# Semaphore waits held by the instruction behind them, on VectorE, ScalarE and GpSimd

### Which function is being tuned?

```python
x = _layernorm(x + _L0_attn_ref(x, ...))            # linear attention, 64 heads of 64
x = _layernorm(x + _L0_xattn_ref(x, ctx, ctx, ...)) # softmax attention, 16 heads of 8
x = _layernorm(x + _L0_ffn_ref(x, ...))             # 8 experts, top 2
x = _layernorm(x + _L1_attn_ref(x, ...))            # conv, SiLU, gated delta rule
x = _layernorm(x + _L1_xattn_ref(ctx, ctx, x, ...)) # elu, prefix sums over the context
x = _layernorm(x + _L1_ffn_ref(x, ...))             # 8 experts, top 2, and a shared one
```

### What does the change do?

A wait instruction that stands directly in front of an instruction on VectorE, ScalarE or GpSimd is dropped, and the instruction holds the wait itself. The helper `chain` now only increments; the instruction behind it holds the wait on `dve_chain`, or, where that one already holds another wait or is of a kind left as it was, a separate wait on `dve_chain` stays. Where two waits stood in front of an instruction, the last is held. TensorE's waits are unchanged, and so are those in front of groups whose first instruction is made in a loop (`h_ready`, `prod_ready`, the scores). The core of the diff:

```diff
-        def chained(eng, name):
-            count = [0]
+        def chained(name):
             def chain(ins):
-                count[0] += 1
+                chain.count += 1
                 ins.then_inc(sem[name], 1)
-                eng.wait_ge(sem[name], count[0])
+            chain.count = 0
             return chain
...
         def stats_dve(chain, t):
             chain(nc.vector.bn_stats(stat[:, t, :], res[:, t, :]))
-            chain(nc.vector.bn_aggr(mv[:, t, :], stat[:, t, :]))
-            nc.vector.tensor_scalar(mv[:, t, 1:2], mv[:, t, 1:2], LN_EPS, None, ALU.add).then_inc(tsem["var"][t], 1)
+            chain(nc.vector.bn_aggr(mv[:, t, :], stat[:, t, :])._wait_ge(sem["dve_chain"], chain.count))
+            nc.vector.tensor_scalar(mv[:, t, 1:2], mv[:, t, 1:2], LN_EPS, None, ALU.add)._wait_ge(sem["dve_chain"], chain.count).then_inc(tsem["var"][t], 1)
 
         def norm_pool(gps, t, count):
-            gps.wait_ge(tsem["var"][t], count)
-            nc.gpsimd.tensor_tensor(mv[:, t, 1:2], mv[:, t, 1:2], mhalf[:, 0:1], ALU.pow).then_inc(tsem["rstd"][t], 1)
+            nc.gpsimd.tensor_tensor(mv[:, t, 1:2], mv[:, t, 1:2], mhalf[:, 0:1], ALU.pow)._wait_ge(tsem["var"][t], count).then_inc(tsem["rstd"][t], 1)
...
         def turn_act(act, t, count, bank):
-            act.wait_ge(tsem["xT_psum"][t], count)
-            nc.scalar.activation(xT[:, tile(t)], bank, ACT.Copy).then_inc(tsem["xT_ready"][t], 1)
+            nc.scalar.activation(xT[:, tile(t)], bank, ACT.Copy)._wait_ge(tsem["xT_psum"][t], count).then_inc(tsem["xT_ready"][t], 1)
...
         def d_act(act):
             yield "proj"
-            act.wait_ge(sem["conv_done"], 1)
-            nc.scalar.activation(d_s[:, 0, :], d_c[:, 0, :], ACT.Silu, bias=c("d_cb")[:, 0:1]).then_inc(sem["silu_done"], 1)
-            act.wait_ge(sem["gates_in"], 1)
-            nc.scalar.activation(d_sm[:, 3, :, 0:HD], d_sm[:, 3, :, 0:HD], ACT.Exp).then_inc(sem["gates_exp"], 1)
+            nc.scalar.activation(d_s[:, 0, :], d_c[:, 0, :], ACT.Silu, bias=c("d_cb")[:, 0:1])._wait_ge(sem["conv_done"], 1).then_inc(sem["silu_done"], 1)
+            nc.scalar.activation(d_sm[:, 3, :, 0:HD], d_sm[:, 3, :, 0:HD], ACT.Exp)._wait_ge(sem["gates_in"], 1).then_inc(sem["gates_exp"], 1)
...
         def conv(chain, a, bank):
             chain(nc.vector.tensor_scalar(d_c[:, a, :], bank[:, 0:S], w[:, 1:2], None, ALU.mult))
+            nc.vector.wait_ge(sem["dve_chain"], chain.count)
...
         def t_act(act, t):
-            act.wait_ge(tsem["tail_dve"][t], 4)
-            nc.scalar.activation(p_q[:, t, :], p_q[:, t, :], ACT.Exp).then_inc(tsem["tail_act"][t], 1)
+            nc.scalar.activation(p_q[:, t, :], p_q[:, t, :], ACT.Exp)._wait_ge(tsem["tail_dve"][t], 4).then_inc(tsem["tail_act"][t], 1)
```

More of the change, by code:

```diff
@@ L413, in f_act @@
                 elif kind == "wo":
-                    act.wait_ge(sem["front_filled"], n + 1)
-                    nc.scalar.activation(osum[:, :, :], double[:, :, 0:D], ACT.Copy).then_inc(sem["front_act_drained"], 1)
+                    nc.scalar.activation(osum[:, :, :], double[:, :, 0:D], ACT.Copy)._wait_ge(sem["front_filled"], n + 1).then_inc(sem["front_act_drained"], 1)
                 yield kind
@@ L559, in x_act @@
             yield "values"
[L560 to L563, removed]
+            nc.scalar.activation(p_t[:, :], p_t[:, :], ACT.Exp)._wait_ge(sem["pkv_clipped"], 1).then_inc(sem["pkv_exp"], 1)
+            nc.scalar.activation(neg_a[:, :], c("d_alog"), ACT.Exp)._wait_ge(sem["small_loaded"], 16).then_inc(sem["alog_exp"], 1)
             yield "prefix"
@@ L735, in c_act @@
                 if e == 2:
-                    act.wait_ge(tsem["shifted"][t], 1)
-                    nc.scalar.activation(gate[:, t, 3, :], gate[:, t, 3, :], ACT.Exp).then_inc(tsem["shifted_exp"][t], 1)
+                    nc.scalar.activation(gate[:, t, 3, :], gate[:, t, 3, :], ACT.Exp)._wait_ge(tsem["shifted"][t], 1).then_inc(tsem["shifted_exp"][t], 1)
                 if e < E:
@@ L749, in c_act @@
                 if e == 4:
-                    act.wait_ge(tsem["gate_psum"][t], 2)
-                    nc.scalar.activation(combT[:, tile(t)], cb[3][0:E, 2 * P:3 * P], ACT.Copy).then_inc(tsem["combT_ready"][t], 1)
+                    nc.scalar.activation(combT[:, tile(t)], cb[3][0:E, 2 * P:3 * P], ACT.Copy)._wait_ge(tsem["gate_psum"][t], 2).then_inc(tsem["combT_ready"][t], 1)
                 yield "expert"
@@ L785, in c_dve @@
             nc.vector.tensor_tensor(att[:, t], values[:, :, 0:DX], rden[:, t, :].unsqueeze(2).to_broadcast([P, HX, DX]),
-                                    ALU.mult).then_inc(tsem["cross_dve"][t], 1)
+                                    ALU.mult)._wait_ge(sem["dve_chain"], chain.count).then_inc(tsem["cross_dve"][t], 1)
             yield "unturn"
@@ L789, in c_dve @@
             dve.wait_ge(tsem["cross_psum"][t], 6)
-            dve.wait_ge(tsem["biased"][t], 1)
-            chain(nc.vector.tensor_tensor(res[:, t, :], cb[2][:, P:2 * P], res[:, t, :], ALU.add))
+            chain(nc.vector.tensor_tensor(res[:, t, :], cb[2][:, P:2 * P], res[:, t, :], ALU.add)._wait_ge(tsem["biased"][t], 1))
+            nc.vector.wait_ge(sem["dve_chain"], chain.count)
             yield "back"
@@ L799, in c_dve @@
                 if e == 0:
-                    dve.wait_ge(tsem["gate_psum"][t], 1)
-                    chain(nc.vector.tensor_tensor(gate[:, t, 0, :], cb[3][:, P:P + E], c("f_bg"), ALU.add))
+                    chain(nc.vector.tensor_tensor(gate[:, t, 0, :], cb[3][:, P:P + E], c("f_bg"), ALU.add)._wait_ge(tsem["gate_psum"][t], 1))
+                    nc.vector.wait_ge(sem["dve_chain"], chain.count)
                     top2_dve(dve, chain, t, 0, 1)
@@ L847, in top2_dve @@
             chain(nc.vector.max(mx8[:, t, :], src))
-            chain(nc.vector.tensor_copy(rep8[:, t, 0:2], mx8[:, t, 0:2]))
-            nc.vector.match_replace(gate[:, t, 1, :], rep8[:, t, :], src, -BIG)
+            chain(nc.vector.tensor_copy(rep8[:, t, 0:2], mx8[:, t, 0:2])._wait_ge(sem["dve_chain"], chain.count))
+            nc.vector.match_replace(gate[:, t, 1, :], rep8[:, t, :], src, -BIG)._wait_ge(sem["dve_chain"], chain.count)
             nc.vector.tensor_scalar(gate[:, t, 3, :], src, mx8[:, t, 0:1], None, ALU.subtract).then_inc(tsem["shifted"][t], 1)
-            dve.wait_ge(tsem["shifted"][t], shift)
-            chain(nc.vector.tensor_tensor(gate[:, t, 2, :], gate[:, t, 1, :], src, ALU.not_equal))
+            chain(nc.vector.tensor_tensor(gate[:, t, 2, :], gate[:, t, 1, :], src, ALU.not_equal)._wait_ge(tsem["shifted"][t], shift))
+            nc.vector.wait_ge(sem["dve_chain"], chain.count)
         def top2_rest_dve(dve, chain, t, shift):
-            dve.wait_ge(tsem["shifted_exp"][t], shift)
-            chain(nc.vector.tensor_tensor(gate[:, t, 4, :], gate[:, t, 3, :], gate[:, t, 2, :], ALU.mult))
+            chain(nc.vector.tensor_tensor(gate[:, t, 4, :], gate[:, t, 3, :], gate[:, t, 2, :], ALU.mult)._wait_ge(tsem["shifted_exp"][t], shift))
+            nc.vector.wait_ge(sem["dve_chain"], chain.count)
             share_dve(chain, t, 4, 4)
@@ L863, in share_dve @@
             chain(nc.vector.tensor_reduce(total, gate[:, t, src, :], AX.X, ALU.add))
-            chain(nc.vector.reciprocal(total, total))
-            ins = nc.vector.tensor_scalar(gate[:, t, dst, :], gate[:, t, src, :], total, None, ALU.mult)
+            chain(nc.vector.reciprocal(total, total)._wait_ge(sem["dve_chain"], chain.count))
+            ins = nc.vector.tensor_scalar(gate[:, t, dst, :], gate[:, t, src, :], total, None, ALU.mult)._wait_ge(sem["dve_chain"], chain.count)
             if dst == 4:
@@ L1051, in d_dve @@
             yield "proj"
-            dve.wait_ge(sem["kqv_psum"], 1)
             chain(nc.vector.tensor_tensor(d_sm[:, 1], fb[1][:, 0:NT * 2 * HD].rearrange("p (t k) -> p t k", t=NT),
-                                          c("d_bias").unsqueeze(1).to_broadcast([P, NT, 2 * HD]), ALU.add))
+                                          c("d_bias").unsqueeze(1).to_broadcast([P, NT, 2 * HD]), ALU.add)._wait_ge(sem["kqv_psum"], 1))
+            nc.vector.wait_ge(sem["dve_chain"], chain.count)
             nc.vector.scalar_tensor_tensor(d_sm[:, 3, :, 0:HD], d_sm[:, 1, :, 0:HD], -1.0, d_sm[:, 1, :, 0:HD], ALU.mult,
@@ L1057, in d_dve @@
                                            ALU.min).then_inc(sem["gates_in"], 1)
-            dve.wait_ge(sem["gates_ln"], 1)
             chain(nc.vector.scalar_tensor_tensor(d_sm[:, 5, :, 0:HD], d_sm[:, 1, :, 0:HD], 0.0, d_sm[:, 4, :, 0:HD],
-                                                 ALU.max, ALU.add))
-            dve.wait_ge(sem["setup_done"], 1)
+                                                 ALU.max, ALU.add)._wait_ge(sem["gates_ln"], 1))
+            nc.vector.wait_ge(sem["dve_chain"], chain.count)
@@ L1066, in d_dve @@
```

(44 more changed lines are left out.)

145 lines of the change are left out of this document (51 added, 94 removed).

### What did one profiled run look like?

One profiled execution on the slowest core, in us unless ns is written; L12 is line 12 of the kernel. 1 busy time (PEld: TensorE's weight loads), 2 busy tenths in 40 slices (PEclk: granted clock), 3 DMA queues, 4 the chain that ended last, 5 costly groups with the idle time before them and its releaser, 6 DMA issues.

```text
span 286.1 us, 7724 instructions; the slowest of 8 cores (282.1 to 286.1 us)
## 1 busy us (share of the span) xinstructions
PE 222.1 (78%) x3004; PEld 192.3 (67%) x3004; DVE 130.7 (46%) x367; ACT 86.1 (30%) x201; POOL 31.5 (11%) x42
## 2 busy tenths in 40 slices
PE   2998999986687694797988836858894778786791
PEld 1886999965676693675878714347783658676791
DVE  3563332324914631533126641667454355475563
ACT  0003122223002000222645405462221215666660
POOL 0000100003304301000000010045202020000000
PEclk9988988889799688555599965669997555999798
DMA  6999769992000000000006800000000000000000
GB/s 158 297 306 268 270 145 218 284 193 45 5 2 5 3 2 0 2 3 0 2 0 206 347 0 0 0 3 5 2 2 2 0 1 0 2 0 5 0 11 9
DMA packets 4995, 20.08 MB, mean 70 GB/s; under 512 B 480, under 2 KB 1376, under 8 KB 4576
## 3 DMA queue, kind: packets, MB, share of 16 engines
q1 hardware_dynamic: 4816, 19.45, 23.8%
q10 hardware_dynamic: 144, 0.13, 0.1%
HBM read 19.45 MB, written 0.13 MB: 68 GB/s over the span
## 4 chain that ended last, share of the span: by engine, by line
PE 61%; DVE 13%; issue 9%; ACT 8%; POOL 5%; DMA 2%; DVEq 1%; POOLq 0%; ACTq 0%
PE front L352 11%; PE front L380 7%; PE front L343 6%; PE back L1257 4%; POOL o_sb L494 3%; PE back L680 2%; PE back L641 2%; DMA x_inT<-in_xT 2%; PE back L698 1%; PE front L623 1%; PE front L369 1%; DVE q_sb L1393 1%; DVE res L887 1%; PE front L680 1%; PE back L651 1%
## 5 line engine op out<-in xcount | busy, mean ns | idle before, releaser
L352 PE MATMUL front<-x_inT,wqkv_sb 128*64 128x128 f32 x512 | 32.9, 298 | 1.0 <-DVE ksum L442 1.0
L352 PEld LDWEIGHTS front<-x_inT,wqkv_sb 128*64 128x64 f32 x512 | 32.2, 152 | 2.0 <-issue 1.8
L343 PE MATMUL front<-x_inT,wqkv_sb 128*128 128x256 f32 x64 | 18.0, 454 | 5.6 <-DMA x_inT<-in_xT 5.6
L1257 PE MATMUL back<-xT,v_sb 128*128 128x128 f32 x120 | 21.0, 320 | 1.7 <-ACT q_sb L1316 0.8
L380 PE MATMUL front<-wqkv_sb,o_sb 64*64 64x128 f32 x512 | 19.2, 320 | 3.4 <-POOL o_sb L494 3.4
L511 POOL TENSOR_TENSOR mv<-mv,mhalf 128x1 f32<-128x1 f32 x12 | 6.6, 549 | 136.5 <-DVE mv L507 136.5
L380 PEld LDWEIGHTS front<-wqkv_sb,o_sb 64*64 64x64 f32 x512 | 18.5, 165 | 4.4 <-issue 4.4
L1257 PEld LDWEIGHTS back<-xT,v_sb 128*128 128x128 f32 x120 | 18.3, 228 | 3.1 <-issue 2.9
L343 PEld LDWEIGHTS front<-x_inT,wqkv_sb 128*128 128x128 f32 x64 | 14.8, 233 | 8.3 <-issue 5.6
L447 DVE SCALAR_TENSOR_TENSOR q_sb<-front,ksum 128x1024 f32<-128x1024 f32 x8 | 9.8, 1224 | 22.4 <-PE front L352 22.4
L403 ACT ACTIVATE v_sb<-front 128x1024 f32<-128x1024 f32 x8 | 8.4, 1051 | 22.1 <-PE front L352 22.0
(11 more groups left out here) (357 smaller groups left out, 433.6 us busy)
## 6 DMA issues: line engine op xcount, KB each, us to landing
wqkv_sb<-in_w_qkv SPq DMA_DIRECT2D x4, 1024.0 KB, 15.6
wqkv_sb<-in_w_o SPq DMA_DIRECT2D x8, 512.0 KB, 7.6
v_sb<-in_g_w SPq DMA_DIRECT2D x1, 3840.0 KB, 14.6
wqkv_sb<-in_w_qkv SPq DMA_DIRECT2D x8, 256.0 KB, 6.4
wqkv_sb<-in_f_w SPq DMA_DIRECT2D x1, 2048.0 KB, 14.9
small_sb<-in_small SPq DMA_DIRECT2D x1, 1519.0 KB, 25.5
small_sb<-in_small SPq DMA_DIRECT2D x1, 836.0 KB, 22.6
x_inT<-in_xT ACTq DMA_DIRECT2D x1, 128.0 KB, 4.3
```

The costliest lines, as they stand in the source:

```text
L343: mm = nc.tensor.matmul(fb[m % 4][:, k * S:(k + 1) * S], wqkv_sb[:, 0, (2 * m + k) * P:(2 * m + k + 1) * P], x_inT[:, :], start=True, stop ...
L352: mm = nc.tensor.matmul(double[half * HALF:(half + 1) * HALF, i // 4, (i % 4) * P:(i % 4 + 1) * P], wqkv_sb[:, w, (8 * m + i) * HA:(8 * m ...
L1257: mm = nc.tensor.matmul(hidden_bank(t, e, w)[:, tile(kf)], g_sb[:, w, a:a + P], xT[:, tile(t)], start=True, stop=True)
```

### How fast was the old version?

| | before |
|---|---|
| time, median of 3 runs (lowest to highest) | 291.23 us (290.53 to 291.9) |
| profiled execution: span of the slowest core | 286.1 us |
| profiled execution: its own time | not listed with the profile |
| TensorE busy | 222.1 us (78%) |
| VectorE busy | 130.7 us (46%) |
| ScalarE busy | 86.1 us (30%) |
| GpSimd busy | 31.5 us (11%) |

### What happened to the run time?

Faster: a run takes 4.0% less time than it did.

| | before | after |
|---|---|---|
| time, median (lowest to highest) | 291.56 us (290.53 to 294.31), 4 runs | 280.95 us (278.69 to 286.12), 4 runs |
| median span of the four cores of die 0, profiled execution | 284.9 us | 275.8 us |
| ScalarE table loads with idle time in front of them | 5 | 1, the first, at the start |

The ratio is 0.9595, 95% interval 0.9536 to 0.9654: the kernel is 4.1% faster, 11.8 us of 291.56; the two medians of the table, over all runs, are 10.6 us apart.

What follows compares the result with a forecast made beforehand. TensorE was taken to hold 61% of the chain that ended last, VectorE, ScalarE and GpSimd 26% together. Table loads 3.3 us plus hand-offs 2.8 us gave 6.1 us: 291.2 - 6.1 = 285.1 us, range 281 to 289.3 us.

Steps and rivals of the forecast that it cites:

- That the kernel gets faster, by two gains: Hand-offs to VectorE, ScalarE and GpSimd: table loads 3.3 us plus hand-offs 2.8 us, together 6.1 us; faster by over 0.5%, chance 0.83.
- What becomes of the table loads: Three ScalarE loads behind waits may run in idle time: 1.28 + 1.28 + 1.08 = 3.64 us, of which 3.3 counted on.
- That the load might take its wait along: ScalarE table loads would still stand behind their waits, leaving only the hand-offs' 2.8 us: 288.4 us.
- The hand-offs, a hundred times a quarter of 0.11 us, 2.8 us: About a hundred converted hand-offs on the chain each give back a quarter of 0.11 us without the separate instruction: 2.8 us.
- The bound of the gain by places that keep a wait, and by TensorE taking up slack: Many places, the convolution chain among them, keep a wait, and TensorE absorbs slack between side-by-side strands; shrinks the gain, unsized.
- A held wait that is resolved later, 294 us: Held waits resolve a quarter of 0.11 us later on the hundred hand-offs, loads unmoved: 294 us; slower by over 0.5%, 0.05.

### Why was the prediction wrong?

The main cause of the measured gain is that a wait instruction of its own costs 0.06 to 0.07 us on a hand-off that it stands in, and that about a hundred such hand-offs lie on the way to the end. With the held waits but without the early table loads, the median span of die 0 fell by 7.1 us, from 285.3 to 278.2 us, while the chain that ended last lost 110 wait instructions (a median of 187 before, 77 then): 0.065 us each. With all of these waits issued twice it gained 107 of them, and the span rose by 7.2 us, to 292.5 us, or by 6.2 us between the medians of all undisturbed dies on the same chip. The second cause is the table loads: with them alone moved in front of the waits the span fell by 4.4 us, to 280.9 us.

- **That the kernel gets faster, by two gains: right.** It went to 0.9595 of the time before (0.9536 to 0.9654). Both gains were there, each without the other.
- **What becomes of the table loads: right in kind, sized too low.** I counted 3.3 us for three loads that stood behind waits. In the profile after, the SiLU's and the gates' load run in the idle time, and the second query's for the most part: TensorE's wait for the SiLU shrank from 3.52 to 2.19 us, VectorE's for the gates' exponents from 2.08 to 0.61 us and for the query's from 1.79 to 0.72 us. The loads alone gave 4.4 us. Part of the excess goes with the clock: on core 0 the stretch from the input projection to the triangular solve became 3.56 us shorter, and there two pairs of matmuls that had run 2.04 and 1.86 us took 1.02 us each, with the granted clock from 175 to 180 us at 0.88 instead of 0.50. On core 3 of the kernel before the pairs already ran in 1.10 and 1.02 us; there the same edit made the stretch 2.09 us shorter, 15.99 us instead of 18.08. The Trainium skill, "ScalarE: Activation LUTs", section "What ACT_TABLE_LOAD costs", gives about 1283 ns for the load and about 1380 ns more for a drain behind it. The trace agrees on the load (1.28 us). For the drain it doesn't: before, the load began at 171.99 us and its activation at 173.28 us.
- **That the load might take its wait along: it didn't.** In the profile after, none of these loads has idle time in front of it.
- **The hand-offs, a hundred times a quarter of 0.11 us, 2.8 us: the step that failed.** The number held, the quarter did not. The gap between two dependent VectorE instructions fell from 0.11 to 0.04 us, and the four hand-offs of a layer norm took 1.37 us from first to last start instead of 1.65, 0.07 us each. That is six tenths of the gap. The hundred held too: 110 wait instructions left the chain, and together they were worth 7.1 us where the sum had 2.8. Some of the 7.1 us may be the clock: the second of the two matmul pairs named above ran in 1.02 us on 6 of 16 cores before and on 7 of 8 with the held waits. The quarter had no row behind it. A row for it can be made: the gap with no wait instruction, with one, and with two is 0.04, 0.11 and 0.18 us. The Trainium skill, "Perfetto Trace Analysis", section "Per-engine timelines", draws the mechanism: an instruction of the sequencer alone waits in the sequencer, which decodes the next one only afterwards, while an instruction of VectorE or ScalarE waits in a queue in front of its engine with its decoding done. The trace agrees as far as it shows the sequencer: before, a piece of 0.02 us of VectorE's sequencer, at the line of the wait, stands in the gap of 0.11 us with 0.03 us in front of it and 0.05 us behind, and with the wait held no such piece stands there.
- **The bound of the gain by places that keep a wait, and by TensorE taking up slack: it bit less than feared.** At 0.065 us for each of the 110 wait instructions, nearly the full price of each was gained. The range ended at 281 us, and the median was 280.95 us, just outside. The range was worked out around the too small second term.
- **A held wait that is resolved later, 294 us: it did not come.** No hand-off looked at is longer than before.
- **The clock of the first 60 us** was not in the prediction, and it looks like a cause: 0.84 before and 1.00 after, from 15 to 60 us of core 0. It isn't one. The kernel before, run again, was granted 0.96 in that stretch (1.00 on five other cores), and its die 0 had a span of 285.3 us where it had been 284.9. In another run of the changed kernel TensorE, at the full clock, idled 4.24 us in one wait before 64.7 us, and began the output products at 73.6 us where the kernel before had begun them at 73.4.

Had the hand-off been taken at 0.07 us, the sum would have been 3.3 + 7 = 10.3 us, 280.9 us. What remains of the 11.8 us lies within the interval of the ratio (10.1 to 13.5 us). It stays open how much of the table loads' 4.4 us and of the held waits' 7.1 us is the clock, which differs between the cores of one execution too; and what the 4.24 us wait was for, which the profile calls "issue".

### What carries over to other kernels?

Count the hand-offs on the chain, not the busy time: a kernel of short instructions pays 0.06 to 0.07 us for each wait instruction on the chain, here 2.5% of the span, and an instruction that holds its wait pays none of it. Look at every table load for idle time in front of it; if the activation behind holds the wait, the load goes into that idle time. Before a gain or a change of clock is credited to an edit, profile the unchanged kernel a second time.

### What did the runs show of the hardware that was not expected?

- A wait instruction has a price of its own even when it is already satisfied: 0.04, 0.11 and 0.18 us lie between dependent VectorE instructions with none, one and two of them, and the second of two is always satisfied.
- The same program was granted 0.84 and 0.96 of the TensorE clock between 15 and 60 us of core 0 in two executions, with spans of 284.9 and 285.3 us (median of die 0).
- In one execution of one program the same two pairs of matmuls took 2.04 and 1.86 us on core 0, granted 0.50 of the clock from 177 to 182 us (1.2 GHz), and 1.10 and 1.02 us on core 3, granted 0.93 (mostly 2.4 GHz); the stretch around them took 19.54 and 18.08 us. One core's stretch compared before and after can hold 1.5 us that the edit did not make.
- A table load whose activation holds the wait runs ahead of that wait: the SiLU's load began at 163.74 us and its activation at 167.30 us, after 2.28 us of idle time; before, 3.77 us of idle time stood in front of the load.
